# Layer 3's latent attention with its steps a quarter of an iteration apart, ScalarE copying the keys out of PSUM and GpSimd laying them block-diagonally from that copy

## The chip, the cores and the metric

The kernel runs on one core of one Trainium2 chip. The metric is the device time of one execution in microseconds (us). A program of four decoder layers runs as one launch; the change touches one of its stages.

## What is computed

The program is a decoder of four layers on 64 sequences of 128 positions and 128 features, all in float32. Each layer adds self-attention, cross-attention and a feed-forward part to `x`. The stage in question is the self-attention of layer 3, which makes keys and values from a latent of 32 features:

```python
x = x + _L3_attn_ref(_layernorm(x, axis=-1), ...)

q, k, v = x @ Wq, x @ Wk, x @ Wv
latent_kv = (k + v) @ W_down_kv              # 32 features
k_rec, v_rec = latent_kv @ W_up_k, latent_kv @ W_up_v
qh, kh, vh = heads(q), heads(k_rec), heads(v_rec)        # 16 heads of 8
scores = einsum('bhqd,bhkd->bhqk', qh, kh) * scale
scores = clip(nan_to_num(scores), -CLAMP, CLAMP)         # CLAMP = 10000
scores = scores * decay
scores = clip(nan_to_num(scores), -CLAMP, CLAMP)
out = einsum('bhqk,bhkd->bhqd', softmax(scores), vh)
return out.reshape(B, S, D_MODEL) @ Wo
```

## The kernel before

One stage follows the other. In `turned_attention` (L1680, called with `latent=True` for this stage at L4249) one body works on one sequence, and bodies overlap: a body `b` is cut into four steps `c` = 0 to 3, and each piece of work has a slot number that says in which body and step it stands. Slot 8, for instance, is step 0 two bodies later, slot -12 is step 0 three bodies earlier. `item` (for work done once a sequence) and `quad` (for work done four times, on four heads each) turn a slot into a sequence. Each engine runs its own list in the order in which its `body` writes it, and waits with `need` on semaphores of the others, so the order within an engine is fixed by hand. Eight bodies stand ahead of a loop of four bodies a turn, more behind it.

For one sequence, by engine:

- GpSimd (POOL) normalises `x` into `xn` (`normalise`, L1801, L1804) and multiplies the clipped scores of four heads by `decay` (L1812).
- TensorE (PE) transposes `xn` (slot TURN), projects it to `q` and to `k + v` (PROJECT), goes down to the latent (SECOND) and up to keys and values (PLACE). All four go to quarters of one PSUM bank, `front`. `scoring_wide` makes all the scores in one go: four groups of 32 rows, two banks in each of `scores[0]` and `scores[1]`. `turn` transposes the exponentials of four heads, `weigh` multiplies them with the values and with ones (`misc` parts 0 and 1), and the last product with `w_o` goes to `misc` part 2 (OUT).
- VectorE (DVE) lays the keys of four groups block-diagonally straight out of PSUM (`lay_keys`, L1903: `kblk` is `front` part 1 times a mask `own_rows`), clips the scores (`clip`, L1882), takes the row maxima behind the decay (`maxima`, L1877), divides by the sums (`divide`, L1887 and L1889) and adds the result to `x` with its statistics (`residual`, L1894 and L149 to L153).
- ScalarE (ACT) takes the exponentials (L1966, four calls for four heads), copies the transposed ones out (`E`, L1978), and copies `xT`, `kvT`, `q`, `latT` and the values `v` out of `front`.

In a step, DVE's list holds first the division if it is due, then `maxima` of the quad that was clipped one step before, then `lay_keys`, then `clip` of this step's quad:

```python
LAG = 1 if latent else 0
NORMALISE, TURN, PROJECT, SECOND, VARIANCE, MIX, VALUE = -15, -12, -10, -9, -8, -5, -8
PLACE, LAY = (-5, -4) if latent else (-3, -3)
EXP, TURN_P, WEIGH, DIVIDE, OUT = 1 + LAG, 2 + LAG, 7 + LAG, 8 + LAG, 9 + LAG
```

The scores of a body may be written only when all four clips of the body before have read the banks (`need(pe, "clipped", b, 4, 0)` in `scoring_wide`), and the first clip waits for all of `scoring_wide`. `misc` is one bank: `weigh` of a sequence waits for `y_added`, which `residual` of the sequence before gives.

The same function with `latent=False` is the rotary attention of layer 0, with other front work, no clip and no decay. It scores in two halves (`scoring(b, 0)` and `scoring(b, 1)`).

Of the kernel before, what the change touches and what calls it, by code (L numbers as in the profile page):

```python
# [27 lines left out]
P = 128  # L28
SC = 77
# [176 lines left out]


def softmax_attention(nc, core, dram, tag, heads_norm=False, context=None, latent=False):

    batch = core.batch
    own = context != "only"
    key_tiles = ([(SC, "ctx")] if context else []) + ([(P, "own")] if own else [])
    NK = sum(n for n, _ in key_tiles)
    CHUNK = min(BANK // NK, 4)  # L220
    NCH = HEADS // CHUNK
    K = HD + 1 if context else HD
    blocks = [(h, t) for h in range(CHUNK) for t in range(len(key_tiles))]
    copy_first = own
    scale = 1.0 if latent else float(HD) ** -0.5

    with ExitStack() as ctx:
        st = Stage(nc, ctx, tag)
        U = UNITS

        def unit_sb(name, shape, dt=F32):
            return [st.sb(f"{name}{u}", shape, dt) for u in range(U)]

        names = [n for n in (tag + "_w_qkv", tag + "_w_q", tag + "_b_q", tag + "_w_k", tag + "_w_kc", tag + "_w_v",
                             tag + "_w_vc", tag + "_aux", tag + "_w_o", tag + "_b_o", tag + "_b_v",
                             tag + "_w_kv", tag + "_w_down", tag + "_w_up_v", tag + "_gb") if n in dram]
        shared = (["rope"] if heads_norm else []) + (["decay"] if latent else [])
        w = {n: st.sb(n + "_s", list(dram[n].shape)) for n in names + shared}

        def W(n):  # L240
            return w[f"{tag}_{n}"]

        xn, xT = unit_sb("xn", [P, P]), unit_sb("xT", [P, P])
        qT, kT = unit_sb("qT", [P, GROUPS, P]), unit_sb("kT", [P, GROUPS, NK])
# [4152 lines left out]
```

## Time and profile before

| what | value |
|---|---|
| runs shown | 10089.55 us median of 3 (10078.87 to 10091.33) |
| the profiled execution | 10094.42 us, its span 10092.6 us |
| busy over the span | PE 7097.1 us (70%), DVE 6291.5 us (62%), ACT 4060.0 us (40%), POOL 2101.9 us (21%) |
| granted TensorE clock over the span | 0.788 |
| this stage, first scores to last scores | 7166.4 to 8024.8 us |

"Busy" counts instructions of an engine, "idle before" the time an engine stood still ahead of an instruction, and behind the arrow stands what ended that time. Times are us, means of single instructions ns. PEld is TensorE's weight load, which runs beside its matmuls. A float32 matmul is recorded as two instructions. The granted clock is a share of full speed: 1.00 is 2.4 GHz, 0.50 is 1.2 GHz. Names of the attention tiles begin with `L_attn_` for every layer; a stretch of time tells the layers apart.

### The profile page before, as it was taken

What the parts mean: (1) busy time and instruction counts of PE and PEld (TensorE: products, weight loads), DVE (VectorE), ACT (ScalarE), POOL (GpSimd) and SP (SyncE); (2) the same over time, 40 slices, a digit from 0 to 9 for tenths busy, and PEclk for the clock granted to TensorE, in tenths of its full rate; (3) what the DMA queues carried; (4) which work ended last, traced back from release to release, by engine and by line L of the source; (5) the groups of instructions that cost most, each with busy time, mean ns of one, the idle gap of its engine ahead of it and who ended that gap; (6) DMA issues with size and microseconds to landing.
All of it is one profiled execution on the core that took longest, in us unless ns stands there. A gap on an engine that the chain in (4) does not pass through costs nothing. (4 is left out here: it accounts for less than half of the span.)

```text
span 10092.6 us, 171257 instructions
## 1 busy us (share of the span) xinstructions
PE 7097.1 (70%) x53370; PEld 4812.9 (48%) x53433; DVE 6291.5 (62%) x16011; ACT 4060.0 (40%) x11071; POOL 2101.9 (21%) x2888
## 2 busy tenths in 40 slices
PE   6989998997545559853340006777676678879999
PEld 4657775665434447621210004665444467745554
DVE  6765555665666668858758884774455544356565
ACT  5855553332333334432150002776555544422222
POOL 6852220000000002200006660552244300000000
PEclk9989998998555559976665555778777788889999
DMA  1000000000000000000030001000000000000000
GB/s 31 0 8 14 13 13 18 0 0 2 0 0 0 0 11 8 8 2 0 8 105 0 0 0 37 0 0 4 3 0 0 14 0 0 0 21 1 0 0 17
DMA packets 107220, 86.17 MB, mean 9 GB/s; under 512 B 31946, under 2 KB 95888, under 8 KB 105872
## 3 DMA queue, kind: packets, MB, share of 16 engines
q1 hardware_dynamic: 106670, 80.72, 2.7%
q10 hardware_dynamic: 290, 2.59, 0.1%
q8 instruction: 89, 1.46, 0.1%
q14 instruction: 171, 1.40, 0.0%
HBM read 56.53 MB, written 22.54 MB: 8 GB/s over the span
## 5 line engine op out<-in xcount | busy, mean ns | idle before, releaser
L2456 ACT ACTIVATE L_ffn_act<-L_ffn_g 128x512 f32<-128x512 f32 x608 | 363.1, 597 | 1366.5 <-PE L_ffn_u L2523 1343.9
L2356 DVE TENSOR_TENSOR L_ffn_hid<-L_ffn_act,L_ffn_u 128x512 f32<-128x512 f32 x576 | 396.2, 688 | 589.4 <-ACT L_ffn_act L2456 548.5
L2521 PE MATMUL L_ffn_g<-L_ffn_xT,L_ffn_w_g 128*128 128x512 f32 x1344 | 696.1, 600 | 0.9 <-ACT L_ffn_xT L2434 0.9
L2479 PEld LDWEIGHTS L_ffn_y<-L_ffn_w_d,L_ffn_hid 128*128 128x128 f32 x4864 | 604.8, 191 | 184.1 <-issue 112.3
L2479 PE MATMUL L_ffn_y<-L_ffn_w_d,L_ffn_hid 128*128 128x128 f32 x4864 | 676.0, 282 | 18.0 <-DVE L_ffn_hid L2358 16.2
L3827 PE MATMUL L_attn_out_y<-L_attn_out_w_o,L_attn_out_ot 128*128 128x128 f32 x128 | 50.9, 502 | 894.2 <-ACT L_attn_out_ot L3816 894.2
L2523 PE MATMUL L_ffn_u<-L_ffn_xT,L_ffn_w_u 128*128 128x512 f32 x1216 | 621.9, 593 | 0.0
L969 POOL TENSOR_TENSOR L_xattn_xn<-x_all,rstd_all 128x128 f32 (+1 forms) x64 | 25.6, 400 | 2202.1 <-ACT L_xattn_keys L1073 2202.1
L3827 PEld LDWEIGHTS L_attn_out_y<-L_attn_out_w_o,L_attn_out_ot 128*128 128x128 f32 x128 | 32.0, 310 | 910.1 <-ACT L_attn_out_ot L3816 895.9
L1978 ACT ACTIVATE L_attn_E<-L_attn_turned 128x512 f32<-128x512 f32 x512 | 308.8, 603 | 351.1 <-PE L_attn_turned L2054 350.7
L2358 DVE TENSOR_TENSOR L_ffn_hid<-L_ffn_hid,L_ffn_wb 128x512 f32<-128x512 f32 x576 | 396.4, 688 | 64.6
L1812 POOL TENSOR_TENSOR L_attn_probs<-L_attn_probs,L_attn_decay_s 128x512 f32<-128x512 f32 x256 | 325.8, 1272 | 501.0 <-DVE L_attn_probs L1882 501.0
L4200 PE MATMUL L_attn_ptp<-ident,L_attn_A 128*128 128x128 f32 x512 | 125.6, 427 | 408.6 <-DVE L_attn_A L4033 408.6
L2022 PE MATMUL L_attn_scores<-L_attn_kblk,L_attn_q 32*128 32x512 f32 x1024 | 279.5, 888 | 172.4 <-DVE L_attn_probs L1882 172.4
L3385 ACT ACTIVATE L_xattn_E<-L_xattn_ring,L_xattn_top 128x128 f32<-128x128 f32 x1024 | 362.0, 380 | 90.3 <-DVE L_xattn_top L3283 90.3
L2054 PEld LDWEIGHTS L_attn_turned<-ident,L_attn_probs 128*128 128x128 f32 x2048 | 243.9, 151 | 305.3 <-issue 218.2
L2054 PE MATMUL L_attn_turned<-ident,L_attn_probs 128*128 128x128 f32 x2048 | 346.0, 301 | 54.7 <-ACT L_attn_probs L1966 54.7
L1966 ACT ACTIVATE L_attn_probs<-L_attn_probs,L_attn_top 128x128 f32<-128x128 f32 x1024 | 326.8, 392 | 127.9 <-DVE L_attn_top L1877 127.9
L2523 PEld LDWEIGHTS L_ffn_u<-L_ffn_xT,L_ffn_w_u 128*128 128x128 f32 x1216 | 231.6, 190 | 291.7 <-issue 291.7
L3726 POOL TENSOR_TENSOR L_attn_rec_state_times_q<-L_attn_rec_S,L_attn_rec_q 128x512 f32<-128x512 f32 x128 | 243.7, 1904 | 606.7 <-issue 421.2
L1835 POOL TENSOR_TENSOR L_attn_hrstd<-L_attn_hvar,L_attn_minus_half 128x32 f32<-128x32 f32 x64 | 348.1, 5439 | 89.7 <-DVE L_attn_hvar L1941 89.7
L4127 ACT ACTIVATE L_attn_E<-L_attn_dist,L_attn_bias,L_attn_slope 128x256 f32<-128x256 f32 x512 | 258.5, 589 | 166.0 <-DVE L_attn_dist L4024 166.0
(645 smaller groups left out, 19344.6 us busy)
## 6 DMA issues: line engine op xcount, KB each, us to landing
L_xattn_kraw<-in_ctx_slots SPq DMA_DIRECT2D x64, 77.0 KB, 2.3
L_xattn_vmain<-in_ctx SPq DMA_DIRECT2D x128, 32.0 KB
L_xattn_vrest<-in_ctx SPq DMA_DIRECT2D x256, 6.5 KB
L_xattn_rzd<-L_xattn_rz SPq DMA_DIRECT2D x64, 64.0 KB, 1.9
L_attn_scratch_q<-L_attn_in_conv_q SPq DMA_DIRECT2D x16, 256.0 KB, 2.3
L_attn_scratch_k<-L_attn_in_conv_k SPq DMA_DIRECT2D x16, 256.0 KB, 2.8
L_attn_scratch_v<-L_attn_in_conv_v SPq DMA_DIRECT2D x16, 256.0 KB, 3.1
L_attn_rec_k<-L_attn_scratch_k SPq DMA_DIRECT2D x1, 4096.0 KB
```

Of the source, the lines that this page charges most:

```text
L1812: pool.tensor_tensor(probs[:, at, :], probs[:, at, :], spread(w["decay"][:, :], 1, 4), ALU.mult)\
L1835: pool.tensor_tensor(hrstd[e][:, :], hvar[e][:, :], minus_half[:, :], ALU.pow).then_inc(s["hrstd_ready"], 1)
L1966: last = act.activation(probs[:, at, :], src, ACT.Exp, bias=top[e][:, at:at + 1])
L1978: act.activation(E[now[1] % 2][:, 4 * k:4 * k + 4, :], turned[:, k % 2, :, :], ACT.Copy)\
L2054: last = pe.transpose(turned[:, k % 2, h, :], probs[:, 4 * k + h, :], core.ident[:, :])
L2356: chain.link(dve.tensor_tensor(hid[j][:, :], act_t[j][:, :], up[j][:, :], ALU.mult))
L2358: dve.tensor_tensor(hid[j][:, :], hid[j][:, :], wb[j][:, :], ALU.mult).then_inc(s["hidden_ready"], 1)
L2456: act.activation(act_t[j][:, :], gp[j][:, :], ACT.Silu).then_inc(s["act_ready"], 1)
L2479: last = pe.matmul(yp[:, t, :], hid[j][:, t * P:(t + 1) * P], w["w_d"][:, k, :], start=(k == 0 and t == 0), stop=(gated and k == NCHK - 1) ...
L2521: last = pe.matmul(gp[j][:, :], w["w_g"][:, k, :], xT[p][:, :], start=True, stop=True)
L2523: last = pe.matmul(up[j][:, :], w["w_u"][:, k, :], xT[p][:, :], start=True, stop=True)
L3385: last = act.activation(E[u][:, at, :], ring[j][:, a, k * P:(k + 1) * P], ACT.Exp, bias=top[u][:, at:at + 1], accum_out=z[u][:, at:at + 1])
```

## The change

The function is taken apart in two: `rotary_attention` (layer 0, same instructions in the same order) and a new `latent_attention` (layer 3). The old `softmax_attention`, which nothing calls, is gone. In the latent stage:

- the slots are new. The quads go clip, maxima, exponentials, transposition in slots 1, 2, 3, 4, one step (a quarter of a body) apart, and the work behind them moves to slots 9 to 12;
- DVE's step is written as division, `clip` of a quad, `maxima` of the quad before it, residual;
- `scoring_wide` is replaced by two halves, `scoring(b, 0)` in step 0 and `scoring(b, 1)` in step 2, which wait for two clips each;
- `lay_keys` leaves DVE. ScalarE copies `front` part 1 to a new tile `kT` in SBUF, ahead of its copy of the values, and GpSimd makes `kblk` from `kT`;
- DOWN (the former SECOND), UP (the former PLACE), PROJECT and TURN have other slots and other waits, since `kT_ready` and `v_ready` now free the bank `front`.

```diff
-    NORMALISE, TURN, PROJECT, SECOND, VARIANCE, MIX, VALUE = -15, -12, -10, -9, -8, -5, -8
-    PLACE, LAY = (-5, -4) if latent else (-3, -3)
-    EXP, TURN_P, WEIGH, DIVIDE, OUT = 1 + LAG, 2 + LAG, 7 + LAG, 8 + LAG, 9 + LAG
+    NORMALISE, TURN, PROJECT, DOWN, UP, LAY = -15, -12, -11, -8, -6, -5
+    CLIP, TOP, EXP, TURN_P, WEIGH, DIVIDE, OUT, RESIDUAL = 1, 2, 3, 4, 9, 10, 11, 12
...
+            def lay_keys(b):
+                need(pool, "kT_ready", b)
+                need(pool, "scores_done", b, 2, -2)
+                pool.tensor_tensor(kblk[b[1] % 2][:, :, :], spread(kT[:, :], 1, 4), spread(w["own_rows"][:, :], 2, P),
+                                   ALU.mult).then_inc(s["k_ready"], 1)
...
+            def place_values(b):
+                need(act, "up_done", b)
+                need(act, "k_ready", b, 1, 0)
+                act.activation(kT[:, :], front[:, 1, :], ACT.Copy).then_inc(s["kT_ready"], 1)
+                need(act, "pv_done", b, 1, 1 - U)
...
             def scoring(b, p):
-                if p == 0:
-                    need(pe, "q_ready", b)
-                    need(pe, "k_ready", b)
-                need(pe, freed, b, 4, 2 * p + 2 - 4)
+                need(pe, "q_ready", b)
+                need(pe, "k_ready", b)
+                need(pe, "clipped", b, 4, 2 * p + 2 - 4)
...
-            def scoring_wide(b):
...
+            def front_free(b):
+                need(pe, "kT_ready", b)
+                need(pe, "v_ready", b)
...
+                    nxt = item(b, c, DOWN)
+                    if nxt:
+                        front_free(back(nxt, 1))
+                        need(pe, "kv_ready", nxt)
+                        need(pe, "q_ready", nxt)
...
+                    nxt = item(b, c, TURN)
+                    if nxt:
+                        front_free(back(nxt, 2))
+                        need(pe, "q_ready", nxt, 1, 0)
+                        need(pe, "xn_ready", nxt)
...
+                    nxt = item(b, c, UP)
+                    if nxt:
+                        need(pe, "lat_ready", nxt)
+                        need(pe, "q_ready", nxt, 1, 2)
...
+                    nxt = item(b, c, PROJECT)
+                    if nxt:
+                        e = nxt[1] % 2
+                        need(pe, "xt_ready", nxt)
+                        need(pe, "lat_ready", nxt, 1, 0)
```

How the instructions of one body stand. First VectorE (DVE), in the steady part of the stage, before: `top` is the maxima, `probs<-scores` the clip, `kblk` the keys laid, `rz` and `oT` the division.

```order
L1877 TENSOR_REDUCE L_attn_top<-L_attn_probs 128x4
L1903 TENSOR_TENSOR L_attn_kblk<-L_attn_front,L_attn_own_rows_s 128x512
L1882 TENSOR_SCALAR L_attn_probs<-L_attn_scores 128x512
L1887 RECIPROCAL L_attn_rz<-L_attn_misc 128x128
L1889 TENSOR_TENSOR L_attn_oT<-L_attn_misc,L_attn_rz 128x128
L1877 TENSOR_REDUCE L_attn_top<-L_attn_probs 128x4
L1882 TENSOR_SCALAR L_attn_probs<-L_attn_scores 128x512
L1877 TENSOR_REDUCE L_attn_top<-L_attn_probs 128x4
L1882 TENSOR_SCALAR L_attn_probs<-L_attn_scores 128x512
L1894 TENSOR_TENSOR x_all<-x_all,L_attn_misc 128x128
```

The same stretch of DVE now, from the residual on:

```order
L1580 TENSOR_SCALAR L_attn_probs<-L_attn_scores 128x512
L1586 TENSOR_REDUCE L_attn_top<-L_attn_probs 128x4
L1567 RECIPROCAL L_attn_rz<-L_attn_misc 128x128
L1569 TENSOR_TENSOR L_attn_oT<-L_attn_misc,L_attn_rz 128x128
L1580 TENSOR_SCALAR L_attn_probs<-L_attn_scores 128x512
L1586 TENSOR_REDUCE L_attn_top<-L_attn_probs 128x4
L1580 TENSOR_SCALAR L_attn_probs<-L_attn_scores 128x512
L1586 TENSOR_REDUCE L_attn_top<-L_attn_probs 128x4
```

Rows of the two read alike, but a clip and the maxima behind it are no longer of the same quad's round trip: the maxima are those of the quad clipped one place earlier, and the row with `kblk` is gone.

TensorE (PE), one body, before: `turned` is the transposition of exponentials, the row of `front` from `xn` the TURN.

```order
L2022 MATMUL L_attn_scores<-L_attn_kblk,L_attn_q 128x512 x4
L2054 MATMUL L_attn_turned<-ident,L_attn_probs 128x128 x4
L2099 MATMUL L_attn_front<-ident,L_attn_xn 128x128
L2022 MATMUL L_attn_misc<-L_attn_E,L_attn_v 32x128 x16
L2022 MATMUL L_attn_misc<-L_attn_E,L_attn_head_ones_s 32x128 x16
L2054 MATMUL L_attn_turned<-ident,L_attn_probs 128x128 x8
L2022 MATMUL L_attn_misc<-L_attn_L_attn_w_o_s,L_attn_oT 128x128
L2022 MATMUL L_attn_front<-L_attn_xT,L_attn_L_attn_w_q_s 128x128
L2022 MATMUL L_attn_front<-L_attn_xT,L_attn_L_attn_w_kv_s 128x128 x2
```

and now, from the start of a body to the second half of its scores:

```order
L1666 MATMUL L_attn_scores<-L_attn_kblk,L_attn_q 128x512 x2
L1684 MATMUL L_attn_turned<-ident,L_attn_probs 128x128 x4
L1666 MATMUL L_attn_front<-L_attn_kvT,L_attn_L_attn_w_down_s 32x128
L1725 MATMUL L_attn_front<-ident,L_attn_xn 128x128
L1684 MATMUL L_attn_turned<-ident,L_attn_probs 128x128 x4
L1666 MATMUL L_attn_front<-L_attn_xT,L_attn_L_attn_w_q_s 128x128
L1666 MATMUL L_attn_front<-L_attn_xT,L_attn_L_attn_w_kv_s 128x128 x2
L1666 MATMUL L_attn_misc<-L_attn_E,L_attn_v 32x128 x16
L1666 MATMUL L_attn_misc<-L_attn_E,L_attn_head_ones_s 32x128 x16
L1666 MATMUL L_attn_scores<-L_attn_kblk,L_attn_q 128x512 x2
```

The projection (the rows with `w_q` and `w_kv`) stood behind the weighing (the rows of `misc` from `E`) and now stands ahead of it; the scores come in two halves, with a good part of the other work between them.

ScalarE (ACT), one body from step 0 to step 3, now:

```order
L1616 ACTIVATE L_attn_probs<-L_attn_probs,L_attn_top 128x128 x4
L1638 ACTIVATE L_attn_E<-L_attn_turned 128x512
L1643 ACTIVATE L_attn_xT<-L_attn_front 128x128
L1649 ACTIVATE L_attn_latT<-L_attn_front 32x128
L1616 ACTIVATE L_attn_probs<-L_attn_probs,L_attn_top 128x128 x4
L1638 ACTIVATE L_attn_E<-L_attn_turned 128x512
L1654 ACTIVATE L_attn_kvT<-L_attn_front 128x128
L1656 ACTIVATE L_attn_q<-L_attn_front 128x128
L1616 ACTIVATE L_attn_probs<-L_attn_probs,L_attn_top 128x128 x4
L1638 ACTIVATE L_attn_E<-L_attn_turned 128x512
```

followed by one more group of exponentials, one more `E`, and then `kT` and `v`. The row of `kT` (L1622) is new, one a body; before, `latT` and `v` stood side by side in one step.

## Rows read from the trace of the kernel before

**Rows 1.** Windows: length, PE, PEld, DVE, ACT, POOL busy (instructions), clock, DMA, GB/s.

```profile
7400.00:7600.00 200.00, 138.92 (x1520) 94.03 (x1512) 118.14 (x252) 117.11 (x370) 85.50 (x89) 0.76 0.00 0
400.00:600.00 200.00, 195.89 (x2246) 123.96 (x2266) 152.27 (x395) 159.15 (x529) 165.43 (x111) 1.00 0.00 0
```

**Rows 2.** Waits from 7150 to 8040 us: total, times, longest (us).

```profile
DVE L_attn_top L1877 <- POOL L_attn_probs L1812: 182.7, 132, 1.4
PE L_attn_scores L2022 <- DVE L_attn_probs L1882: 172.4, 63, 4.1
DVE L_attn_rz L1887 <- PE L_attn_misc L2022: 161.0, 62, 3.6
```

**Rows 3.** Timeline, one body of the stage: start, duration (us), engine, line, instruction.

```profile
7505.02 2.09 PE L2022 MATMUL L_attn_scores<-L_attn_kblk,L_attn_q 32*128 32x512 f32 x8 [2.71 <-DVE L_attn_probs L1882]
...
7508.30 1.52 PE L2022 MATMUL L_attn_misc<-L_attn_E,L_attn_v 128*32 128x128 f32 x32
...
7510.76 0.96 DVE L1887 RECIPROCAL L_attn_rz<-L_attn_misc 128x128 f32<-128x128 f32 x1 [2.53 <-PE L_attn_misc L2022]
...
7511.97 0.67 DVE L1877 TENSOR_REDUCE L_attn_top<-L_attn_probs 128x4 f32<-128x512 f32 x1
...
7512.56 0.68 DVE L1882 TENSOR_SCALAR L_attn_probs<-L_attn_scores 128x512 f32<-128x512 f32 x1
...
7514.62 0.69 DVE L1877 TENSOR_REDUCE L_attn_top<-L_attn_probs 128x4 f32<-128x512 f32 x1 [1.38 <-POOL L_attn_probs L1812]
...
7518.63 2.09 PE L2022 MATMUL L_attn_scores<-L_attn_kblk,L_attn_q 32*128 32x512 f32 x8 [2.71 <-DVE L_attn_probs L1882]
```

**Rows 4.** Tile `kblk`, 7150 to 8045 us: ns min/median/max, first and last start.

```profile
L2022 PE MATMUL L_attn_scores<-L_attn_kblk,L_attn_q x512: 692/1056/1218, 7166.4 to 8024.8; 32*128 32x512 f32 x171
L1903 DVE TENSOR_TENSOR L_attn_kblk<-L_attn_front,L_attn_own_rows_s x64: 680/681/692, 7161.4 to 8012.0; 128x512 f32<-128x512 f32 x64
```

**Rows 5.** Timeline of the same body: the copies of ACT and PE's projection.

```profile
7512.32 0.30 PEld L2022 LDWEIGHTS L_attn_front<-L_attn_xT,L_attn_L_attn_w_q_s 128*128 128x128 f32 x2
...
7512.54 0.53 PEld L2022 LDWEIGHTS L_attn_front<-L_attn_xT,L_attn_L_attn_w_kv_s 128*128 128x128 f32 x4
...
7512.67 1.28 ACT L1966 ACTIVATE L_attn_probs<-L_attn_probs,L_attn_top 128x128 f32<-128x128 f32 x4 [0.76 <-DVE L_attn_top L1877]
...
7514.34 0.26 ACT L1989 ACTIVATE L_attn_kvT<-L_attn_front 128x128 f32<-128x128 f32 x1
7514.49 0.27 ACT L1991 ACTIVATE L_attn_q<-L_attn_front 128x128 f32<-128x128 f32 x1
...
7514.90 0.38 PE L2022 MATMUL L_attn_front<-L_attn_kvT,L_attn_L_attn_w_down_s 128*32 128x128 f32 x2 [0.24 <-ACT L_attn_q L1991]
...
7517.00 0.25 ACT L1996 ACTIVATE L_attn_latT<-L_attn_front 32x128 f32<-32x128 f32 x1
```

**Rows 6.** Timeline of layer 0's rotary attention: half scores, residual, turn, weighing, division.

```profile
508.09 0.30 PEld L2022 LDWEIGHTS L_attn_scores<-L_attn_kblk,L_attn_q 32*128 32x128 f32 x4 [0.42 <-issue]
508.38 0.28 DVE L1894 TENSOR_TENSOR x_all<-x_all,L_attn_misc 128x128 f32 x1
...
509.15 0.42 PEld L2054 LDWEIGHTS L_attn_turned<-ident,L_attn_probs 128*128 128x128 f32 x4 [0.76 <-issue]
...
509.46 1.29 DVE L1877 TENSOR_REDUCE L_attn_top<-L_attn_scores 128x4 f32<-128x512 f32 x2
...
511.04 0.81 PEld L2022 LDWEIGHTS L_attn_misc<-L_attn_E,L_attn_v 128*32 128x32 f32 x32 [0.17 <-issue]
...
513.06 0.96 DVE L1887 RECIPROCAL L_attn_rz<-L_attn_misc 128x128 f32<-128x128 f32 x1 [1.14 <-PE L_attn_misc L2022]
```

**Rows 7.** The page's costliest groups: POOL's two products of 128x512.

```profile
L1812 POOL TENSOR_TENSOR L_attn_probs<-L_attn_probs,L_attn_decay_s 128x512 f32<-128x512 f32 x256 | 325.8, 1272 | 501.0 <-DVE L_attn_probs L1882 501.0
...
L3726 POOL TENSOR_TENSOR L_attn_rec_state_times_q<-L_attn_rec_S,L_attn_rec_q 128x512 f32<-128x512 f32 x128 | 243.7, 1904 | 606.7 <-issue 421.2
```

**Rows 8.** Timeline at the start of the stage: the projection after idle time.

```profile
7152.88 0.97 PEld L2022 LDWEIGHTS L_attn_front<-L_attn_xT,L_attn_L_attn_w_kv_s 128*128 128x128 f32 x4
```

More of the change, by code:

```diff
@@ L1696, in ring_sb @@
             return [st.sb(f"{name}{u}", shape, dt) for u in range(n)]
[L1698 to L1699 removed]
+        own_names = ("_w_ab", "_w_v", "_w_o", "_b_o", "_gb")
+        names = [tag + n for n in own_names] + ["own_rows", "head_ones"] + ["first_row", "rope"]
+        w = {n: st.sb(n + "_s", list(dram[n].shape)) for n in names}
@@ new lines, in rotary_attention, with count, number, back @@
+        s |= {n: st.sem(n) for n in ("mixed_ready", "sq_ready", "var_ready", "hrstd_ready", "mix_step", "placed_ready")}
+        n_loads = 16 * (len(names) + 1)
+        block = ctx.enter_context(nc.Block())
+        def count(b, per=1, extra=1):
+            i, at = b
+            return at * per + extra if i is None else i * (U * per) + (at * per + extra)
+        def number(b):
+            return count(b, 1, 0)
+        def back(b, d):
+            return (b[0], b[1] - d)
+        def real(b):
+            return b[0] is not None or 0 <= b[1] < batch
@@ new lines, in need, with item, quad @@
+        def need(eng, sem, b, per=1, extra=1):
+            if b[0] is not None:
+                eng.wait_ge(s[sem], count(b, per, extra))
+            elif count(b, per, extra) > 0:
+                eng.wait_ge(s[sem], min(count(b, per, extra), per * batch))
+        def item(b, c, slot):
+            d, at = divmod(slot, NS)
+            return back(b, d) if at == c and real(back(b, d)) else None
+        def quad(b, c, slot):
+            d, k = divmod(c - slot, NS)
+            return (back(b, -d), k) if real(back(b, -d)) else (None, None)
@@ new lines, in walk @@
+        def walk(eng, body, first, last):
+            for n in range(-FORWARD, 2 * U):
+                body((None, n), first)
+            with eng.Fori(0, (batch - 2 * U) // U - 1) as i:
+                links = None
+                for u in range(U):
+                    links = body((i, 2 * U + u), links)
+                if links is not None:
+                    links.close()
+            for n in range(batch - U, batch + D + 1):
+                body((None, n), last)
+        @block.sync
```

1074 lines of the change are left out of this document (338 added, 736 removed).

## The prediction

> **What bounds the kernel now.** I looked first at the windows, to see whether any engine is full in this stage. None is: in 200 us PE is busy for 139, DVE for 118, ACT for 117 and POOL for 86, and TensorE is granted 0.76 of its clock [rows 1]. The second row of the same view shows the rotary attention of layer 0, built alike: PE 196 of 200 us, clock 1.00. So the stage is bound by waiting, and the next view is the waits: DVE's maxima wait for POOL's decay (182.7 us), PE's scores for DVE's clip (172.4 us), DVE's division for PE's weighing (161.0 us) [rows 2]. They form a ring, and the timeline lets one walk round it [rows 3]: the scores start at 7505.02 and hold PE, with one turn and a transposition behind them, until the weighing at 7508.30 (3.28 us); 2.46 us later the division may start, at 7510.76; maxima 0 start 1.21 us after it, clip 1 comes at 7512.56, and then every quad is a round trip, clip on DVE, decay on POOL, maxima on DVE, of 2.06 us from clip to maxima (7512.56 to 7514.62), since DVE has nothing to put between. A second such trip and the clip of quad 3 bring the next scores at 7518.63. One body is 13.61 us, and that is also the mean over the stage: the scores' first record starts at 7166.4 and their last at 8024.8, about 1.1 us into its group, so 63 intervals take 857.3 us [rows 4].
>
> **What the change does to that ring.** Three edges go.
>
> (a) DVE puts the clip of quad k+1 between the decay of quad k and its maxima. Two DVE passes of this size start 0.59 us apart (7511.97 and 7512.56, rows 3), so a quad costs DVE 1.2 us where it cost 2.65 (7511.97 to 7514.62). The decay needs 1.27 us [rows 7] plus some 0.1 of handing over, and clip plus maxima cover 1.2 to 1.3: an idle rest of at most 0.3 us where POOL is behind.
>
> (b) The scores come in halves, each waiting for two clips of the body before. Before, the scores stood in the ring; now half 0 has to be ready only when clip 0 is due, a whole residual and two passes after its banks are free.
>
> (c) `lay_keys` leaves DVE: 64 passes of 0.68 us [rows 4]. Its copy `kT` is new on ACT, 64 times some 0.15 us of its queue, as kvT to q takes (7514.34 to 7514.49, rows 5). The pass on POOL is priced between 1.27 us (the decay, same shape, one operand spread alike) and 1.90 us (the other POOL product of 128x512) [rows 7]; I take 1.27, since the decay is the nearer form. POOL then has 5 passes of 1.27 and two short ones, about 7.3 us a body. On its queue the pass stands ahead of the decay of quad 3 and waits for `kT`; `kT` is written about 4.5 us after a division began (steps 1 and 2 below), so the pass and decay 3 end at 7.0, and maxima 3 are over 1.9 us ahead of the next division. At 1.90 us they still are by 1.3 us. So the price of this pass does not enter the time.
>
> **What becomes the bound.** Sums per body are now about 7.1 us on DVE (8 passes of 0.6, division 1.21, residual 1.08 from 508.38 to 509.46 [rows 6]), 7.6 on ACT (four times 1.67 for exponentials and `E`, six small copies of 0.15 [rows 5]), 7.3 on POOL and about 7.7 on PE at full clock. None is the period, because a new ring closes through all of ACT's list. Start at the division of sequence b-2, in step 2 of body b:
>
> 1. DVE: the division holds 1.21 us (7510.76 to 7511.97, rows 3), clip 1 follows with 0.60, then maxima 0 with 0.69 and 0.03 to hand over: 2.53 us until ACT may start the exponentials of quad 0.
> 2. ACT: the exponentials and `E` of quad 3 take 1.67 (7512.67 to 7514.34), `kT` and `v` some 0.15 each [rows 5]: 1.98 us until the exponentials of quad 1, which the next body's step 0 begins with.
> 3. ACT: again 1.67, `xT` 0.16, and `latT` to its end 0.25 [rows 5]: 2.08 us.
> 4. PE: the projection waits for both copies. Handing over takes 0.1 (q ends at 7514.76, PE starts at 7514.90), its weight loads span 0.75 (7512.32 to 7513.07, rows 5). The weighing stands behind the projection in PE's list. It begins 0.17 us later and lets the division start 2.02 us after that (511.04 to 513.06) [rows 6]. Together 3.04 us.
>
> The ring is 2.53 + 1.98 + 2.08 + 3.04 = **9.63 us**, and it closes on the next division. All its edges are orders in a list or waits that stand in the code, so at these durations it can't be shorter; what might make it longer I went through edge by edge. The turn of quad 3 is done 2.7 us after the division and is wanted at 3.7. The turn of quad 2, behind the second half of the scores (1.06 us, 508.09 to 509.15, rows 6), is done at 1.8, and `E` of quad 2 then leaves ACT free at 2.3, where 2.53 is wanted: 0.2 us to spare. The residual of the sequence before is over about 1.4 us ahead of the weighing. PE's longest idle stretch, ahead of the turn of quad 1, is some 0.7 us (from the transposition of `xn`, which needs `v` copied, to the end of the exponentials of quad 1). The wait that replaces the old one is the division's for the weighing: I expect DVE to stand there for about 2 us a body, and ACT to be the engine with the least room.
>
> Step 4 uses the durations of the rotary stage, at a granted clock of 1.00. At this stage's own (0.76) the weighing to the division took 2.46 us (7508.30 to 7510.76, rows 3) and 0.33 instead of 0.17 ahead of it. I take the full clock, since the list of PE now has about 7.7 us of work in 9.63 with no gap over 0.7 us, while before it stood still for 2.71 us ahead of every scoring [rows 3]; the rotary stage, at 196 of 200 us busy, is nearer. The other end is kept for the range.
>
> **The sum.** 63 intervals of 13.61 - 9.63 = 3.98 us are 251 us. The pipeline is one step deeper at either end, `kT` and the slower laying add about 0.9 us to the first sequence, and the last bodies, with no front work, run faster: together I take +1 us. The profiled execution took 10094.4 us, so 9844 us; it stood 5 us above the median of the runs, which would give 9840. I predict **9842 us**. About 0.2% (20 us) is what a measurement of this kernel can tell from no change.
>
> **The rivals.**
>
> - *The clock does not recover.* PE's many short pauses might keep the granted clock near 0.76. Then the ring has 2.46 and 0.33 in step 4, T is 10.23 us, and the time 10094 - 63 x 3.38 = 9881 us; with the projection slow as well (0.97 us for loads that take 0.53 [rows 8, 5]) T is about 11 and the time 9930. Against it: the rotary stage has pauses of 0.17 and 0.42 us [rows 6] at a clock of 1.00 [rows 1]. By the Trainium skill (page "TensorE: Matmul & The Clock Gate", section "A second HAM failure mode: psum-queue depth-cycling") a TensorE that idles briefly between groups while it goes round its PSUM banks swings between its two rates; by that rule this rival would be the forecast, and the rotary row does not agree with it. Chance 0.16.
> - *POOL becomes the bound.* Its decays now run beside DVE's passes, where DVE used to stand still. If each of its five long passes took 1.90 us [rows 7], its list would be about 10.5 us, and the time 10094 - 63 x 3.1 = 9899 us. Against it: the mean of 1272 ns is over all 256 decays [rows 7], and DVE's list has had the residual beside one in four of them. Chance 0.04.
> - *The new ring is looser than I read it* and DVE waits only for the residual-to-weighing edge: residual end, weighing, division, 8.4 us a body, 9763 us. It would need the projection to be ready before the residual. Chance 0.03.
> - *Slower.* The place is PE's list. If the clock stays at its lower level throughout, its 7.7 us of work become about 15.2 (loads of 0.97 for 0.53 us show the ratio [rows 8, 5]), PE is the bound, and the time is 10094 + 63 x 1.6 = 10195 us. It decides from a granted clock below 7.7 / 13.61 = 0.57. The start of the stage shows such a stretch, but behind a change of stage without PE work. Chance 0.02.
> - *In between*: two of these at once, or an edge that I did not see, with T from 10.6 to 13.3 us: 9905 to 10074 us. Chance 0.05; a hundredth of it I put within 0.2%.
>
> **How the numbers follow.** The forecast has 0.70. Its own spread, some 0.3 us a body either way, is 9822 to 9865. The range takes in the first rival's milder form and POOL's: 9820 to 9905 us holds 0.70 + 0.12 + 0.04, about 0.85. Faster by over 0.2%: 0.97 (the forecast, both mild rivals, the looser ring and most of the rest); within 0.2%: 0.01; slower: 0.02.
>
> **What the profile after would show.** Right: bodies 9.5 to 9.8 us apart; clock in the stage 0.95 or more; DVE waiting for POOL at `top` under 0.5 us a body (2.8 before); DVE's largest wait at the reciprocal, about 2 us, ended by PE; ACT busy for most of a body; `kblk` on POOL at 1.27 us; PE starting the projection just behind `latT`. Wrong: a weighing that starts behind `y_added` instead of behind the projection, PE at its lower level in the stage, decays over 1.3 us, or ACT waiting for turns in step 3. Any other stage that moves would be outside this account.

## The result and the profile after

The kernel after takes 9838.92 us (median of 4 runs, 9827.01 to 9853.49), the kernel before 10090.44 us (median of 4, 10078.87 to 10091.95). The ratio is 0.9754, its 95% interval 0.9737 to 0.9771: 251 us less. The forecast was 9842 us. The profiled execution of the kernel after took 9827.01 us, its span is 9825.2 us. Some executions of these kernels, of the kernel before too, take about 100 us more, at a lower granted clock behind this stage, so a kernel with a single execution is compared below by the length of the stage and not by its total.

The windows of the kernel after, same columns as before [rows 1]: length, PE, PEld, DVE, ACT, POOL busy (instructions), clock, DMA, GB/s.

```profile
7400.00:7600.00 200.00, 184.90 (x2163) 120.95 (x2163) 159.49 (x337) 162.77 (x546) 143.14 (x147) 1.00 0.00 0
```

PE is busy for 185 of 200 us where it was for 139, and the granted clock is 1.00 where it was 0.76 [rows 1]. The tile view of `kblk` (ns min/median/max, first and last start) gives the length of the stage:

```profile
L1666 PE MATMUL L_attn_scores<-L_attn_kblk,L_attn_q x512: 587/692/1218, 7156.1 to 7761.5; 32*128 32x512 f32 x171
```

Scores from 7156.1 to 7761.5 us, where they ran from 7166.4 to 8024.8 [rows 4]: 253.0 us less in the stage. Divided by 63 that is 9.61 us a body, ends included, where it was 13.63; the steady bodies take 9.53. The two spans differ by 267.4 us. The other 14.4 are 10.3 ahead of the first scores and 4.1 behind the last, in code that is the same; in the runs below, the first scores start anywhere from 7151 to 7167 us, so they are scatter.

The waits from 7150 to 7800 us (total, times, longest):

```profile
DVE L_attn_rz L1567 <- PE L_attn_misc L1666: 98.8, 64, 3.0
...
DVE L_attn_top L1586 <- POOL L_attn_probs L1544: 15.3, 67, 1.2
```

The maxima's wait for the decay fell from 182.7 to 15.3 us [rows 2], 0.24 us a body. DVE's largest wait is now the reciprocal's for the weighing, as forecast. One body in the timeline (start, duration, engine, line, instruction, idle before):

```profile
7455.43 1.13 PE L1666 MATMUL L_attn_scores<-L_attn_kblk,L_attn_q 32*128 32x512 f32 x4
7455.57 0.96 DVE L1567 RECIPROCAL L_attn_rz<-L_attn_misc 128x128 f32<-128x128 f32 x1 [1.48 <-PE L_attn_misc L1666]
...
7457.18 0.60 ACT L1638 ACTIVATE L_attn_E<-L_attn_turned 128x512 f32<-128x512 f32 x1 [1.48 <-PE L_attn_turned L1684]
...
7458.07 1.28 ACT L1616 ACTIVATE L_attn_probs<-L_attn_probs,L_attn_top 128x128 f32<-128x128 f32 x4 [0.30 <-DVE L_attn_top L1586]
...
7459.26 0.57 ACT L1638 ACTIVATE L_attn_E<-L_attn_turned 128x512 f32<-128x512 f32 x1
...
7459.73 0.26 ACT L1622 ACTIVATE L_attn_kT<-L_attn_front 128x128 f32<-128x128 f32 x1
7459.89 0.27 ACT L1626 ACTIVATE L_attn_v<-L_attn_front 128x128 f32<-128x128 f32 x1
7460.05 1.27 ACT L1616 ACTIVATE L_attn_probs<-L_attn_probs,L_attn_top 128x128 f32<-128x128 f32 x4
...
7460.15 1.04 POOL L1535 TENSOR_TENSOR L_attn_kblk<-L_attn_kT,L_attn_own_rows_s 128x512 f32<-128x512 f32 x1
...
7461.15 1.27 POOL L1544 TENSOR_TENSOR L_attn_probs<-L_attn_probs,L_attn_decay_s 128x512 f32<-128x512 f32 x1
7461.22 0.58 ACT L1638 ACTIVATE L_attn_E<-L_attn_turned 128x512 f32<-128x512 f32 x1
...
7461.64 0.81 DVE L153 COPY stat_all<-L_attn_mv 128x2 f32 x1
7461.69 0.27 ACT L1643 ACTIVATE L_attn_xT<-L_attn_front 128x128 f32<-128x128 f32 x1
7461.85 0.25 ACT L1649 ACTIVATE L_attn_latT<-L_attn_front 32x128 f32<-32x128 f32 x1
...
7462.21 0.30 PEld L1666 LDWEIGHTS L_attn_front<-L_attn_xT,L_attn_L_attn_w_q_s 128*128 128x128 f32 x2 [0.35 <-ACT L_attn_xT L1643]
...
7463.08 0.81 PEld L1666 LDWEIGHTS L_attn_misc<-L_attn_E,L_attn_v 128*32 128x32 f32 x32
...
7465.10 0.96 DVE L1567 RECIPROCAL L_attn_rz<-L_attn_misc 128x128 f32<-128x128 f32 x1 [1.47 <-PE L_attn_misc L1666]
```

Read it as the ring of the prediction. Division 7455.57; the exponentials of quad 0 at 7458.07 (2.50 us); those of quad 1 at 7460.05, behind `E`, `kT` and `v` (1.98); `latT` done at 7462.10 (2.05); projection 7462.21, weighing 7463.08, next division 7465.10 (3.00). Together 9.53 us. Behind 7458.07 no row of ACT has idle time before it until `latT`; PE's projection starts 0.11 us behind `latT`. One row was not foreseen: DVE's copy of the statistics (L153, 128x2) takes 0.81 us here. It ends at 7462.45, and POOL's decay, which was running, at 7462.42. ACT's only long idle time is the 1.48 us ahead of `E` of quad 2, in step 2, which the ring passes on DVE.

### The profile page after: what moved, and what is told of

It is laid out like the page before. It is cut to its first block and busy times, and to the rows that moved or that the text cites. A ratio compares the mean times of both kernels' runs of the same rounds, so it can differ in the third digit from the quotient of the medians.

```text
span 9825.2 us, 171436 instructions
## 1 busy us (share of the span) xinstructions
PE 7054.1 (72%) x53433; PEld 4767.4 (49%) x53433; DVE 6254.1 (64%) x15947; ACT 4045.8 (41%) x11135; POOL 2160.0 (22%) x2952
## 5 line engine op out<-in xcount | busy, mean ns | idle before, releaser
L2134 PE MATMUL L_ffn_wb<-L_ffn_rT,L_ffn_pick_b 96*128 96x512 bf16 (+1 forms) x896 | 322.0, 384 | 0.0
L3804 PEld LDWEIGHTS L_attn_ptp<-ident,L_attn_A 128*128 128x128 f32 x512 | 103.3, 229 | 418.5 <-DVE L_attn_A L3637 388.7
L3781 PE MATMUL L_attn_op<-L_attn_xn,L_attn_AT 128*128 128x16 f32 x1024 | 230.0, 375 | 90.7 <-ACT L_attn_AT L3739 90.7
```

What stands on the lines that cost most here:

```text
L2134: last = pe.matmul(wb[j][:, :], pick[0:rows, k, :], rT[p][n][:, :], start=(n == 0), stop=(n == len(BLOCKS) - 1))
```

## The experiments

Two kernels were timed in rounds, the others have one execution. Each starts from the kernel after. "Period", or "us a body", is the time from one division to the next in the steady part; "over the stage" is the time from the first scores to the last, divided by 63, which includes the ends.

### The parts of the change, one undone at a time

**scores_wide.** The scores in one go again, in step 0:

```diff
-                    if real(b) and c % 2 == 0:
-                        scoring(b, c // 2)
+                    if real(b) and c == 0:
+                        scoring_wide(b)
```

> The changed kernel, but all four groups of scores in one go at step 0, behind the fourth clip of the body before (its period, from the first and last block of keys laid, is about 9.54 us). Ring theory: the scores come back into the ring: clip 3 ends 4.6 us after the division, 2.05 for the scores, then turn 0, E, xT, latT, projection, weighing: about 11.3 us a body, time about 9950. Theory that PE's list (92% busy) is the bound: the same matmuls in fewer waits, 9.5 us a body or a little less, about 9835.

Measured: 10058.76 us. The tile view, two bodies from division to division as windows, and the timeline:

```profile
L1666 PE MATMUL L_attn_scores<-L_attn_kblk,L_attn_q x512: 587/692/1218, 7163.5 to 7880.1; 32*128 32x512 f32 x171
```

```profile
7416.32:7426.71 10.39, 7.59 (x104) 5.46 (x104) 7.61 (x17) 8.00 (x27) 6.81 (x7) 1.00 0.00 0
7404.39:7416.32 11.93, 9.13 (x104) 5.91 (x105) 7.71 (x17) 7.88 (x26) 6.79 (x7) 0.86 0.00 0
```

```profile
7404.39 0.96 DVE L1567 RECIPROCAL L_attn_rz<-L_attn_misc 128x128 f32<-128x128 f32 x1 [3.49 <-PE L_attn_misc L1666]
...
7408.99 1.97 PE L1666 MATMUL L_attn_scores<-L_attn_kblk,L_attn_q 32*128 32x512 f32 x8 [2.63 <-DVE L_attn_probs L1580]
...
7416.32 0.96 DVE L1567 RECIPROCAL L_attn_rz<-L_attn_misc 128x128 f32<-128x128 f32 x1 [2.92 <-PE L_attn_misc L1666]
...
7420.91 1.14 PE L1666 MATMUL L_attn_scores<-L_attn_kblk,L_attn_q 32*128 32x512 f32 x8 [2.63 <-DVE L_attn_probs L1580]
```

The scores run from 7163.5 to 7880.1 us, 11.37 us a body over the stage, and not 9.5, which the sum of PE's work would give. PE stands 2.63 us for the last clip before it may score, as in the kernel before (2.71, rows 3), and DVE then stands 2.3 to 3.5 us for the weighing. But this mean joins two things. The granted clock is no longer 1.00: over 7400 to 7600 us it is 0.87. In the bodies that have it at 1.00 the period is 10.4 us, in the others 11.5 to 12.5, at 0.73 to 0.86. So at the same clock the scores in one go cost 0.9 us a body, and the lower clock, which came with PE's wait, about as much again. The expected 11.3 us was met by luck: it had 2.05 us for the scores, which is their price at the lower level. At the full level the four groups hold PE for 1.07 us (from 7420.91 to the next transposition at 7421.98), no longer than the two groups of one half do in the kernel after (1.06, from 7455.43 to 7456.49). The total is 231.5 us over the kernel after by the spans, of which the stage is 111; 113 lie behind it.

**maxima_behind_own_clip.** One number: the maxima of a quad directly behind its own clip.

```diff
-    CLIP, TOP, EXP, TURN_P, WEIGH, DIVIDE, OUT, RESIDUAL = 1, 2, 3, 4, 9, 10, 11, 12
+    CLIP, TOP, EXP, TURN_P, WEIGH, DIVIDE, OUT, RESIDUAL = 1, 1, 3, 4, 9, 10, 11, 12
```

> The changed kernel, but DVE takes the maxima of a quad right behind its own clip, so that the decay on POOL is a round trip again. Ring theory: four quads of 2.66 us, the division 1.21 and the residual 1.08 make DVE's list about 13.0 us a body, time about 10055, most of the gain gone. Theory that the shorter DVE list (keys laid elsewhere) or the split scores gave the gain: 9.5 to 11 us.

Measured: 10148.53 us.

```profile
L1666 PE MATMUL L_attn_scores<-L_attn_kblk,L_attn_q x512: 587/692/1218, 7156.3 to 8017.3; 32*128 32x512 f32 x171
```

```profile
7500.74 0.68 DVE L1580 TENSOR_SCALAR L_attn_probs<-L_attn_scores 128x512 f32<-128x512 f32 x1
...
7502.81 0.69 DVE L1586 TENSOR_REDUCE L_attn_top<-L_attn_probs 128x4 f32<-128x512 f32 x1 [1.39 <-POOL L_attn_probs L1544]
```

Clip, decay, maxima are a round trip again, 2.07 us from clip to maxima with 1.39 of them idle, and a body takes 13.67 us over the stage (861.0 over 63), 0.7 over the expectation; where that comes from stays open. The granted clock is 0.82 from 7400 to 7600 us. So with the round trip in place, the halves and the laying on POOL bring nothing (13.63 before, 13.67 here); without the halves, the rest of the change brings 2.3 us (13.63 to 11.37); all together 4.0 (to 9.61). The halves are worth 1.8 us once the round trip is gone, half of it by way of the clock, and nothing before.

**keys_on_vector.** DVE lays the keys straight out of PSUM, behind a clip of step 0; no `kT`, no pass on POOL:

```diff
-                pool.tensor_tensor(kblk[b[1] % 2][:, :, :], spread(kT[:, :], 1, 4), spread(w["own_rows"][:, :], 2, P),
+                dve.tensor_tensor(kblk[b[1] % 2][:, :, :], spread(front[:, 1, :], 1, 4), spread(w["own_rows"][:, :], 2, P),
...
-                act.activation(kT[:, :], front[:, 1, :], ACT.Copy).then_inc(s["kT_ready"], 1)
```

> The changed kernel, but the keys are laid by DVE straight out of PSUM again (behind clip 3, after ACT's copy of the values), without kT and without POOL's pass. Ring theory: DVE has room and kT's 0.16 us leave the ring, so 9.35 to 9.5 us a body, 9825 to 9837: the move that the change is named after gives nothing or costs 10 us. Theory that DVE's list is what was relieved: 0.6 us a body more, 10.1 us, about 9877.

Measured: 9819.04 us. The timeline, one body:

```profile
7417.91 0.96 DVE L1558 RECIPROCAL L_attn_rz<-L_attn_misc 128x128 f32<-128x128 f32 x1 [1.43 <-PE L_attn_misc L1664]
...
7422.38 0.68 DVE L1582 TENSOR_TENSOR L_attn_kblk<-L_attn_front,L_attn_own_rows_s 128x512 f32<-128x512 f32 x1
...
7424.54 0.17 DVE L153 COPY stat_all<-L_attn_mv 128x2 f32 x1
...
7427.29 0.96 DVE L1558 RECIPROCAL L_attn_rz<-L_attn_misc 128x128 f32<-128x128 f32 x1 [1.28 <-PE L_attn_misc L1664]
```

9.38 us a body, 0.15 less than the kernel after: just the place of `kT` in ACT's queue, which the ring goes through. Every fourth body takes 9.55, so the mean gain is 0.11. DVE had the room for 0.68 us; the copy L153 takes 0.17 us. So moving the keys off DVE does not save anything in this stage: it costs 0.11 us a body on average.

**keys_on_vector_timed.** The same kernel in five rounds.

> The kernel after with the keys laid by VectorE out of PSUM, once more and in rounds: its single run took 9819 us where the kernel after took 9827, and its period was 9.38 us against 9.53. If that difference is the period's, it should be 63 times 0.15, some 9 us under the kernel after: a ratio to the kernel before of 0.9735 to 0.9745 where the kernel after has 0.9754. If the laying on GpSimd is worth something over the whole program, the ratio is 0.976 or more.

Measured: 9817.18, 9825.37, 9830.92, 9921.89, 9924.82 and 9927.52 us; ratio 0.9767, interval 0.9719 to 0.9815. The totals can't tell it from the kernel after (0.9754). The stage can: 595.0 us from first to last scores in the first profile of this kernel and 595.9 in this one, 605.4 in the kernel after. That is 10 us, where 9 were expected: 6.8 of them come in the first 58 intervals between divisions (546.3 us, 553.1 in the kernel after), the rest at the end of the stage. On the total it stays unshown.

### Is the ring the bound

**copies_on_ring.** Two spare ACT copies of 128x128, between `E` and `xT`, where the ring passes:

```diff
+                        for r in range(2):
+                            act.activation(spare[r][:, :], W("w_o")[:, :], ACT.Copy).then_inc(s["spare_done"], 1)
                         need(act, "xt_done", nxt)
```

> The changed kernel with two more 128x128 copies on ACT a body (from a weight to spare tiles that nothing reads), between E of quad 0 and xT. Ring theory: they stand in the ring and each adds its 0.25 to 0.3 us: 10.1 us a body, about 9874. PE-bound theory: ACT was busy for 163 of 200 us and has room for them, 9.54 us, 9839.

```profile
7403.13 0.96 DVE L1568 RECIPROCAL L_attn_rz<-L_attn_misc 128x128 f32<-128x128 f32 x1 [1.87 <-PE L_attn_misc L1670]
...
7409.26 0.51 ACT L1645 ACTIVATE L_attn_spare<-L_attn_L_attn_w_o_s 128x128 f32<-128x128 f32 x2
...
7413.07 0.96 DVE L1568 RECIPROCAL L_attn_rz<-L_attn_misc 128x128 f32<-128x128 f32 x1 [1.86 <-PE L_attn_misc L1670]
```

Measured: 9860.19 us, 9.94 us a body (one body of the stage took 11.55), 0.41 more for 0.40 us of copies (0.51 for the pair in the row, the second beginning while the first ends). The price of a copy was expected at 0.28 and is 0.20.

**copies_off_ring.** The same two copies in step 2, ahead of `E` of quad 2, where ACT stands idle for 1.48 us.

```diff
+                    if now and c == 2:
+                        need(act, "spare_done", now, 2, 0)
+                        for r in range(2):
+                            act.activation(spare[r][:, :], W("w_o")[:, :], ACT.Copy).then_inc(s["spare_done"], 1)
```

> The changed kernel with the same two spare copies on ACT, but in step 2, between the exponentials of quad 3 and E of quad 2, where ACT stood still for 1.48 us. Ring theory: not in the ring, 9.54 us a body, 9839. Theory that ACT's total is the bound: 10.1 us as with the copies at the other place, 9874.

Measured: 9824.64 us, 9.53 us a body. The same work costs 0.41 us at one place and nothing at another: the period is the ring, not ACT's total.

**keys_laid_twice.** POOL makes the pass of `kblk` twice (once into a spare tile).

```diff
+                pool.tensor_tensor(twin[:, :, :], spread(kT[:, :], 1, 4), spread(w["own_rows"][:, :], 2, P), ALU.mult)
                 pool.tensor_tensor(kblk[b[1] % 2][:, :, :], spread(kT[:, :], 1, 4), spread(w["own_rows"][:, :], 2, P),
```

> The changed kernel with POOL's pass for the keys made twice (once into a spare tile), 1.04 us more on POOL. As I predicted, the price of this pass does not enter the time: 9.54 us a body. Against it stands what the trace after shows of the 2-element copy of the statistics: it ends when POOL's decay ends. If DVE's copy really is held until POOL's pass is over, the decay of quad 3 and with it y_added come 1.04 us later, 0.47 us behind where the weighing starts now: 10.0 us a body, about 9868.

Measured: 9851.47 us, 9.53 us a body.

```profile
7415.46 0.96 DVE L1569 RECIPROCAL L_attn_rz<-L_attn_misc 128x128 f32<-128x128 f32 x1 [0.96 <-PE L_attn_misc L1668]
...
7420.04 1.04 POOL L1536 TENSOR_TENSOR L_attn_twin<-L_attn_kT,L_attn_own_rows_s 128x512 f32<-128x512 f32 x1
...
7421.04 1.04 POOL L1537 TENSOR_TENSOR L_attn_kblk<-L_attn_kT,L_attn_own_rows_s 128x512 f32<-128x512 f32 x1
...
7421.53 0.57 DVE L153 COPY stat_all<-L_attn_mv 128x2 f32 x1
...
7422.04 2.53 POOL L1546 TENSOR_TENSOR L_attn_probs<-L_attn_probs,L_attn_decay_s 128x512 f32<-128x512 f32 x2
...
7424.99 0.96 DVE L1569 RECIPROCAL L_attn_rz<-L_attn_misc 128x128 f32<-128x128 f32 x1 [0.96 <-PE L_attn_misc L1668]
```

One more pass of 1.04 us on POOL changes nothing, so its price does not enter the time, as the prediction had it. What I expected of the copy of the statistics missed: I thought it would be held until decay 3 was over, and it ended at 7422.10, with the second pass (7422.08), ahead of the decay. It gets in when the pass that was running is over.

**stats_through_psum.** The same statistics, with `bn_aggr` into the free part 3 of `misc` and the copy from there:

```diff
-                take_stats(dve, chain, core, n, bn, mv).then_inc(s["y_added"], 1)
...
+                chain.link(dve.bn_aggr(misc[:, 3, 0:2], bn[:, :]))
+                dve.tensor_copy(core.stat[:, n, :], misc[:, 3, 0:2]).then_inc(s["y_added"], 1)
```

> The changed kernel with the aggregated statistics written to an unused part of the PSUM bank misc, and copied from there to their place, so that the copy reads PSUM and not SBUF. If the copy is held by POOL because both go through SBUF interfaces that they share, it now takes about 0.2 us instead of 0.81; the body stays at 9.54 us, since the ring does not pass through it. If it is held for another reason (order, a semaphore), it stays at 0.8.

Measured: 9849.54 us, 9.54 us a body. The group of this line (instructions, busy us, mean ns, idle before):

```profile
L1579 DVE COPY stat_all<-L_attn_misc 128x2 f32 (+1 forms) x52 | 8.3, 159 | 7.1
```

From PSUM the copy takes 0.16 us where it took 0.81 (808 ns over 49 in the kernel after), beside the same decays. The long copy is one from SBUF to SBUF that has to wait for POOL's pass. The period does not move, since the residual has 0.6 us to spare ahead of the weighing; DVE stands 1.96 us before the reciprocal instead of 1.48.

### Opening the ring

**weigh_first.** PE's list has the weighing ahead of the projection, which takes the projection out of step 4 of the ring:

```diff
+                    done = item(b, c, WEIGH)
+                    if done:
+                        weigh(done)
                     nxt = item(b, c, PROJECT)
...
-                    done = item(b, c, WEIGH)
-                    if done:
-                        weigh(done)
```

> The changed kernel with PE's weighing ahead of the projection in step 1. Ring theory: the projection and the ACT copies ahead of it leave the ring; the weighing then starts behind y_added, 6.9 us after the division: 9.0 to 9.2 us a body, about 9810. PE-bound theory: the same list in another order, 9.54 us, 9839.

Measured: 9834.9 us, 9.50 us a body: a miss.

```profile
7410.55 0.96 DVE L1567 RECIPROCAL L_attn_rz<-L_attn_misc 128x128 f32<-128x128 f32 x1 [0.97 <-PE L_attn_misc L1666]
...
7411.39 0.28 ACT L1654 ACTIVATE L_attn_kvT<-L_attn_front 128x128 f32<-128x128 f32 x1 [1.72 <-PE L_attn_front L1666]
...
7413.53 1.26 ACT L1616 ACTIVATE L_attn_probs<-L_attn_probs,L_attn_top 128x128 f32<-128x128 f32 x4
...
7415.18 0.27 ACT L1622 ACTIVATE L_attn_kT<-L_attn_front 128x128 f32<-128x128 f32 x1
...
7415.60 1.04 POOL L1535 TENSOR_TENSOR L_attn_kblk<-L_attn_kT,L_attn_own_rows_s 128x512 f32<-128x512 f32 x1 [0.46 <-PE L_attn_scores L1666]
...
7416.60 1.27 POOL L1544 TENSOR_TENSOR L_attn_probs<-L_attn_probs,L_attn_decay_s 128x512 f32<-128x512 f32 x1
...
7416.75 1.14 DVE L153 COPY stat_all<-L_attn_mv 128x2 f32 x1
...
7418.04 1.08 PE L1666 MATMUL L_attn_misc<-L_attn_E,L_attn_v 128*32 128x128 f32 x32 [0.56 <-DVE stat_all L153]
...
7420.05 0.96 DVE L1567 RECIPROCAL L_attn_rz<-L_attn_misc 128x128 f32<-128x128 f32 x1 [0.98 <-PE L_attn_misc L1666]
```

Two things took the place of the old edge. ACT now stands 1.72 us at `kvT` for the late projection, and the exponentials of quad 0 start 2.98 us behind the division, not 2.50. And the held copy is on the ring: `kT` 7415.18, pass 7415.60, decay 3 from 7416.60 to 7417.87, copy from 7416.75 to 7417.89, weighing 7418.04.

**weigh_first_copies_later.** As weigh_first, with the copies `kvT` and `q` one step later in ACT's list, behind the exponentials of step 2.

```diff
-                    nxt = item(b, c, PROJECT)
+                    nxt = item(b, c, PROJECT + 1)
                     if nxt:
                         need(act, "projected", nxt)
...
```

> weigh_first moved the weighing ahead of the projection and kept the period at 9.50 us, because ScalarE's copies kvT and q then waited for the late projection, and VectorE's copy of the statistics ended only with GpSimd's decay. Here the two copies stand one step later in ScalarE's list, behind the exponentials of quad 3, so ScalarE no longer stands for the projection. Theory A (both causes count): the residual ends 6.9 us behind a division as in the kernel after, and the weighing takes 2.1 us from there, so about 9.0 us a body and about 9795 us for the program. Theory B (only ScalarE's wait mattered, the held copy lies beside other work): 8.4 us a body, 9756 us. Theory C (the hold alone sets the period): 9.5 us, 9835 us.

Measured: 9840.5 us; divisions 9.50 and 9.42 us apart, 9.54 over the stage. The two causes of theory A did not add up as I had written: ACT's wait only moved. The exponentials of quad 0 still start 2.98 us behind the division, since `E` of quad 2 now waits 1.20 us for its transposition, and the copy, 1.14 us long, ends 7.35 us behind the division. Then the hold does set the period.

**weigh_first_all.** The same, and the statistics by way of PSUM as above.

> As weigh_first_copies_later, and with the statistics taken by way of a free part of the PSUM bank misc, from which the copy takes 0.16 us instead of 0.8 to 1.1. Theory A: the 0.6 us of the held copy go too, 8.4 to 8.5 us a body, about 9760 us. Theory B (the held copy lies beside other work): the same period as weigh_first_copies_later. If another engine's list is the bound (TensorE's work is 7.7 us a body, ScalarE's 7.6), the period could still not be under 7.7 us.

Measured: 9803.28 us (median of 6, 9781.91 to 9913.41), ratio 0.9721, interval 0.9674 to 0.9768. Windows and timeline:

```profile
7400.00:7600.00 200.00, 196.41 (x2293) 129.41 (x2292) 164.82 (x364) 173.30 (x585) 154.07 (x158) 1.00 0.00 0
```

```profile
7406.72 0.96 DVE L1567 RECIPROCAL L_attn_rz<-L_attn_misc 128x128 f32<-128x128 f32 x1 [0.83 <-PE L_attn_misc L1670]
...
7409.19 0.60 ACT L1649 ACTIVATE L_attn_E<-L_attn_turned 128x512 f32<-128x512 f32 x1 [1.20 <-PE L_attn_turned L1688]
...
7415.66 0.96 DVE L1567 RECIPROCAL L_attn_rz<-L_attn_misc 128x128 f32<-128x128 f32 x1 [0.90 <-PE L_attn_misc L1670]
```

8.94 and 8.87 us a body; the scores run from 7163.1 to 7727.4 us, 8.96 a body over the stage and 41 us under the kernel after. Without the hold the stage's mean falls from 9.54 to 8.96 us, so on the ring the hold costs some 0.6. But it does not reach 8.4: PE is busy for 196 of 200 us, as the rotary stage is [rows 1], and `E` of quad 2 waits 1.20 us for PE, which has projection, half scores and transposition in a row behind the weighing. Here PE's own work of 8.7 us a body (196.41 of 200, by 8.9) is nearly the period, where I had summed 7.7. Whether the scores in one go, which hold PE for 1.07 us a body less, would be better here was not run. Four of the six runs are 9782 to 9810 us, below all four of the kernel after, but the intervals of the two ratios overlap and the two were not timed together: the advantage in the total is likely and not shown.

**weigh_first_keys_on_vector.** As weigh_first_copies_later, with DVE laying the keys by the edit of keys_on_vector, whose place in DVE's list is

```diff
+                    nxt = item(b, c, LAY + 1)
+                    if nxt:
+                        lay_keys(nxt)
```

> As weigh_first_copies_later, but VectorE lays the keys straight out of PSUM behind a clip of step 0, with no kT and no pass on GpSimd; statistics as in the kernel after. The pass of 0.68 us now stands between the division and the residual. Theory A (the chain is division, VectorE's list to the residual, weighing): 8.4 + 0.68 = 9.1 us a body if the copy of the statistics is not held, 9.6 if the decay of quad 3 still holds it. Theory D (GpSimd's pass for the keys was what delayed the copy in weigh_first, and VectorE has room): 8.4 to 8.6 us.

Measured: 9815.84 us; 9.35 and 9.42 us a body. The copy of the statistics is not held (0.17 us), and the period is 0.3 over the 9.1 of the theory that the chain runs through VectorE's list: the pass waits 0.38 us for `v`, which itself is late because of the same wait of `E` for PE. Then come maxima, residual, copy and the weighing, which waits for it.

## Why the prediction was right, and where it was off

The ring was read rightly: 2.53, 1.98, 2.08 and 3.04 us were forecast, 2.50, 1.98, 2.05 and 3.00 measured, all four edges where they were named. The two ACT runs with copies show that the period hangs on this ring and not on a sum, and keys_on_vector that `kT` is on it with its 0.15 us. That the total came within 3 us of 9842 is luck: the four executions spread over 26 us, and two misses cancel in the sum (below).

- *(a), the round trip*: right: the maxima's wait is 0.24 us a body. It and the laying bring 2.3 us of the 4.0 without (b), at a granted clock that is 0.87 then and not 1.00.
- *(b), scores in halves*: right; in the kernel after, PE's loads for the scores stand idle 0.20 us a body, and undoing it brings back the wait of 2.6 us and 0.9 us of the period at the same clock. That it is worth this only beside (a), that without it the clock falls too, and that it makes PE's own list 1.06 us longer, the prediction did not say.
- *(c), the keys*: the pass takes 1.04 us and not 1.27. The nearer row was the wrong one to price it by, and the value lies below both ends of the range that I kept; the step after it, that this price does not enter the time, held, even at twice the pass. Seen alone, (c) is a loss of 0.11 us a body.
- *The sum of PE*: too low, and given without its working. I had 7.7 us a body; the windows of the kernel after give 184.90 of 200, which is 8.8 a body of 9.53. With the scores in one go and the clock at 1.00, PE is busy for 7.59 us a body (scores_wide): the halves hold PE twice for 1.06 us where one go holds it for 1.07. The ring did not rest on this sum. The looser-ring rival (8.4 us, 9763 us) did: with PE busy for 8.7 us or more it could hardly have come. And with the projection out of the way, as it asks for, other edges stood at 8.9 to 9.5 us.
- *The clock*: 1.00, the full level, as taken from the rotary row, up to the last bodies. PE has pauses of up to 0.76 us ahead of a transposition and keeps it. By the rule of the Trainium skill that was weighed ahead (page "TensorE: Matmul & The Clock Gate", section "A second HAM failure mode: psum-queue depth-cycling") such short pauses make the engine swing between its rates; in this stage the trace does not agree.
- *POOL as the bound*: its decays take 1.27 to 1.29 us beside DVE's passes. Refuted.
- *DVE before the reciprocal*: about 2 us forecast, 1.48 measured. The term that was missed is the copy of the statistics, 0.17 us when POOL is still (keys_on_vector) and 0.81 here. The trace of the kernel before already had it: 0.48 us beside a decay. It took from two reserves as well: residual to weighing 0.6 us instead of 1.4, and maxima 3 to division 1.5 instead of 1.9 (they end at 7463.63, from their start at 7462.96). None of them was used up, so the time is right in spite of it. In weigh_first_copies_later the same copy stands on the ring and costs some 0.6 us a body.
- *The sum*: 63 x 3.98 = 251 us, less 1 for the ends, were forecast, 253.0 measured over the stage. Two misses cancel in it. From 13.65 to 9.53 us between divisions the steady part saves 4.12 a body, which would be 260 us. The ends take back 7, where I had 1: I had the last bodies run faster, and three of them take 10.2, 9.9 and 9.8 us. The granted clock is 0.83 there (7741 to 7771 us), and the weighing's products from `E` and `v` take 1.93 us instead of 1.08.
- *The prices of two rivals* were summed wrongly, which changed no range: PE's 7.7 us at the lower level are 14.1 by the ratio shown (0.97 to 0.53) and not 15.2, so 10125 us and not 10195; the looser ring of 8.4 us gives 9766 us and not 9763.

## What to carry to other kernels

Sum the ring, not the engines: walk from one event of a body to the same event of the next through lists and waits, and a test with spare work at a place on the ring and at one off it tells whether the walk was right. Before taking work off an engine, ask whether that engine is on the ring where the work stands, and whether the one that gets the handover is: here 0.68 us of DVE cost nothing and the copy of 0.15 us on ACT did. When a part of a change is undone, compare bodies at the same granted clock, or the clock's share is booked to that part. When one edge is cut, the next stands close by (9.53, 9.50, 9.42, 8.9), so price the reserves of the others first, the longest engine's list among them.

## What the runs showed of the hardware

**POOL's decay and its pass for the keys hold a copy on DVE until they end.** The copy of 128x2 from SBUF to SBUF takes 0.17 us with POOL still, 0.57 behind a pass that has 0.55 to go (7421.53 to 7422.10 and 7422.08), 0.81 behind one with 0.78 to go, 1.14 behind one with 1.12 to go, and 0.16 from PSUM, always. The clips (PSUM to SBUF), the maxima and the residual on DVE show no such lengthening, nor does the aggregation of the statistics ahead of the copy, which takes 0.18 us beside the same passes. By the Trainium skill (page "SBUF — State Buffer", section "SBUF: two separate sides") GpSimd and a VectorE operation that uses both of its ports take a shared pair of SBUF ports for a whole instruction, and the later one fully blocks. In this stage the trace agrees: the ends of copy and pass coincide within 0.03 us in all 60 bodies of the kernel after in which a decay was running. In layer 0's rotary attention it does not: there the same copy takes 0.17 us in the middle of a POOL pass of 5.44 us, a power (the copy at 105.63 us, the pass from 103.86 to 109.30, in the kernel after), 60 times out of 60. So it depends on the pass, and what tells the two kinds apart is open.

**Four row groups of scores take PE no longer than two.** At a granted clock of 1.00 four groups (32x512 each) hold it for 1.07 us (scores_wide, 7420.91) and two for 1.06 (kernel after, 7455.43); at the lower level it is 2.02 us for four (kernel before, 7505.02) and 2.01 for two (maxima_behind_own_clip, 7304.85). So two halves cost PE twice what one go does.

**The stage behind can lose 94 us at a lower clock.** keys_on_vector was profiled twice, with spans of 9817.2 and 9923.0 us. The attention stage is 595.0 and 595.9 us long, and behind its last scores follow 2071.4 and 2165.1 us. The window 8250 to 8450 us, in the cross-attention behind it, in the one and in the other:

```profile
8250.00:8450.00 200.00, 172.88 (x1242) 149.79 (x1240) 79.51 (x201) 93.51 (x176) 0.00 (x0) 0.85 0.00 0
```

```profile
8250.00:8450.00 200.00, 182.14 (x1092) 155.14 (x1092) 69.55 (x172) 82.44 (x154) 0.00 (x0) 0.69 0.00 0
```

The granted clock is 0.85 and 0.69 over the same code, so PE spends more of the second at the lower of its two levels, 1.2 GHz. In this window the kernel before and the kernel after show 0.86; scores_wide, maxima_behind_own_clip and weigh_first_all 0.68 to 0.69. What decides it stays open: it differs between two executions of one kernel.
